# GpSimd's gather of x at the destinations waits for the table of places after 12 of 49 groups

## The chip, the cores and the metric

The kernel runs on one core of a Trainium2 chip. The metric is the device time of one execution in microseconds; the median of three runs is given. The engines are TensorE (PE; its weight loads are PEld), VectorE (DVE), ScalarE (ACT), GpSimd (POOL) and SyncE (SP); SP and ACT issue plain DMAs, GpSimd issues the indirect ones (gathers and scatters).

## What is computed

A stack of four graph layers with residuals and layer norms on 100000 nodes of 64 features and 50000 edges sorted by destination. Each layer gathers rows at the edges' sources and sums them at the destinations:

```python
edge_index = jnp.stack([src, dst])
x = _layernorm(x + _L0_gnn_ref(x, edge_index, edge_weight, ...))   # TAGConv, 5 hops, twice
x = _layernorm(x + _L1_gnn_ref(x, edge_index, ...))                # SAGE mean, then GATv2
x = _layernorm(x + _L2_gnn_ref(x, edge_index, ...))                # SAGE mean
x = _layernorm(x + _L3_gnn_ref(x, edge_index, ...))                # GAT
# a hop of L0:
msg = h[row] * norm[:, None]
h = jax.ops.segment_sum(msg, col, num_segments=N_NODES)
```

## The kernel before

The 50000 edges lie on 128 partitions with 391 edges each (T); with one spare column that makes 49 groups (NG) of eight columns (K8). One indirect DMA gathers one column: 128 rows of 64 floats. A group is eight gathers into one of six ring buffers (RING), and a sum over it on VectorE.

The opening stage prepares the hops, and this is where the change lies. Four pieces of work run side by side:

1. *xc*: GpSimd gathers the rows of x at the destinations, 49 groups of eight gathers (`xc_gpsimd`, L1109; all gathers go through the helper at L756). SP stores each group to DRAM (L1540). A group's gathers wait until the store of the group six before it has landed (L1114).
2. *The table of places*: for each node it holds the row of xc with that node, and the node's degree factor. VectorE makes one-hot blocks (L1274 to L1278), TensorE multiplies them in 31 steps of 16 small matmuls (L1185), ScalarE moves the products, and TensorE and VectorE add them up (L1158, L1225, L1228). The semaphore `tabled` stands at 16 when the last addition is done; a few VectorE instructions later the table is final.
3. *x with places*: DRAM gets a copy of x whose rows are two words longer, with the table's two values in front. x is copied in 98 blocks of 1024 nodes (DB) through three buffers, in by L1517 and out by L1526 on SP. The first 66 blocks (LATER) go out without their values, and ScalarE's queue stores these separately, 66 DMAs of 8 KB in pieces of 8 bytes (L1293). The other 32 blocks wait until VectorE has put the table's values into the buffer (`table_place`, L1300 and L1301; SP's wait is L1525).
4. *Weights* are combined by TensorE and VectorE once the table is done. The last piece of it, on VectorE at L397, waits for two DMAs (L281) that ScalarE issues behind the 66 table stores.

SP's queue is one program in order: for each group g it copies blocks 2g and 2g + 1, waits for the group's gathers, stores them (L1540), and from g = 34 on issues the loads and stores of the "dense" steps (L615, L470), the layers' work for nodes without edges, which fill gaps on the other engines. So blocks 66 to 97 belong to groups 33 to 48.

The first hop gathers from x with places; GpSimd begins it when all 98 blocks, the 66 table stores and the 49 stores of xc have landed. The hops, the dense steps and the later layers follow and are the same in both kernels.

Of the kernel before, what the change touches and what calls it, by code (L numbers as in the profile page):

```python
# [105 lines left out]
def bass_gnn_resnorm(nc, x, src, dst, edge_weight, edge_weight1, W0, b0, W1, b1, W_sl, b_sl, W_sr, Wg_l, bg_l,  # L106
# [5 lines left out]
    def sem(name, total):  # L112

        if name not in handles:
            handles[name], counted[name] = nc.alloc_semaphore(name), 0
        s = Sem(handles[name], counted[name])
        counted[name] += total
        return s
# [490 lines left out]
    def node_rows(b):  # L609

        return b * BLOCK, min(P, (N - b * BLOCK) // K8)
# [102 lines left out]
    def columns(tab, g, base=0):  # L714

        return tab[base:base + RP, :].rearrange("(p c) d -> p c d", c=C)[:, g * K8:(g + 1) * K8, :]
# [37 lines left out]
    def gather(e, tab, index, into, top):  # L754

        return e.indirect_dma_start(out=into, out_offset=None, in_=tab,  # L756
                                    in_offset=bass.IndirectOffsetOnAxis(ap=index, axis=0), bounds_check=top,
                                    oob_is_err=False)
# [230 lines left out]
    def main():  # L989
        with ExitStack() as ctx:  # L990
# [20 lines left out]
            scratch = [c[:].rearrange("p m a n -> p (m a n)")[:, i * C:(i + 1) * C] for c in cat for i in range(5)]  # L1011
            scratch += [c[:].rearrange("p m k d -> p (m k d)")[:, i * C:(i + 1) * C] for c in ybuf for i in range(7)]
            d, dnext, one, l_, dw, dc, rw, rc, rr, deg, cnt, _, r_, ipt, irest, sc = scratch[0:16]
            lf = flast
            small = sb(ctx, "small", [P, 24])
# [36 lines left out]
            tallied, tabled = sem("summed", 16), sem("added", 16)  # L1052
# [34 lines left out]
            EARLY = 17  # L1087
            FREE = 16
            PER_GROUP = 2
            LATER = PER_GROUP * (NG - FREE)  # L1090
            placed_x = sem("shares_in_bank", DB - LATER)
            SLOTS = len(hops) * NG + FREE
            LATE = (len(ups) - 1) * NG

            def early(slot):
                return (slot + 1) / SLOTS * (EARLY * DENSE_STEPS + 2 * APART)
# [12 lines left out]
            def xc_gpsimd(e):  # L1109
                e.wait_ge(*dst_in(48))  # L1110
                last_row = e.to_reg(N - 1)
                for g in range(NG):
                    i = g % RING
                    e.wait_ge(*xc_put[i](16 * (g // RING)))  # L1114
                    for k in range(K8):
                        t = g * K8 + k
                        gather(e, x, dsti[:, t:t + 1], flat(ring[i])[:, k * D:(k + 1) * D], last_row).then_inc(xc_got[i].handle, 16)
# [170 lines left out]
            def table_store(e):  # L1288
                e.wait_ge(*tv(6))
                for b in range(LATER):  # L1290
                    at, n = node_rows(b)
# [4 lines left out]
            def table_place(e, b):  # L1296
                i = b % 3
                n = node_rows(b)[1]
                e.wait_ge(*xs_out[i](16 * (b // 3)))
                e.tensor_copy(xs[i][0:n, :, 0].bitcast(I32), table[0:n, b, :, 0].bitcast(I32))  # L1300
                e.tensor_copy(xs[i][0:n, :, 1], table[0:n, b, :, 1]).then_inc(placed_x.handle, 1)  # L1301

            def flat(a):

                return a[:].rearrange("p k d -> p (k d)")[:, 0:K8 * D]
# [158 lines left out]
            with nc.Block() as block:  # L1464
                @block.gpsimd
                def _(e):
                    e.wait_ge(*iv(V["cleared"]))
                    e.iota(iot[0], pattern=[[1, C]], base=0, channel_multiplier=C).then_inc(counted_.handle, 1)
                    e.iota(iot[1], pattern=[[-1, C]], base=T, channel_multiplier=0).then_inc(counted_.handle, 1)
                    e.iota(steps_i, pattern=[[1, STEPS]], base=0, channel_multiplier=0).then_inc(counted_.handle, 1)  # L1470
                    e.iota(tnum, pattern=[[P, 4]], base=0, channel_multiplier=1).then_inc(counted_.handle, 1)
                    weights_gpsimd(e)
                    xc_gpsimd(e)
                    e.wait_ge(*table_put(16 * LATER))
                    for i in range(3):
                        e.wait_ge(*xs_out[i](16 * len(range(i, DB, 3))))
                    for i in range(RING):
                        e.wait_ge(*xc_put[i](16 * in_slots(RING, lambda g: 1)[i]))
                    for st, before in zip(in_order, [None] + in_order):
                        if st is ups[0]:  # L1480
                            for i in range(2):
                                e.wait_ge(*y_put[i](16 * (HOPS + 1) * in_slots(2, lambda g: 1)[i]))
                        elif before is not None:
                            for i in range(3):
                                e.wait_ge(*before.stored[i](16 * in_slots(3, lambda g: 1)[i]))
                        stage_gpsimd(e, st)

                @block.sync
                def _(e):
# [23 lines left out]
                    def x_in(b):  # L1513
                        i = b % 3
                        at, n = node_rows(b)
                        e.wait_ge(*xs_out[i](16 * (b // 3)))
                        e.dma_start(xs[i][0:n, :, 2:XW], x[at:at + n * K8, :].rearrange("(p k) d -> p k d", k=K8)  # L1517
                                    ).then_inc(xs_in[i].handle, 16)

                    def x_out(b):  # L1520
                        i = b % 3
                        at, n = node_rows(b)
                        e.wait_ge(*xs_in[i](16 * (b // 3 + 1)))
                        if b >= LATER:
                            e.wait_ge(*placed_x(b - LATER + 1))  # L1525
                        e.dma_start(x66_rows[at:at + n * K8, :].rearrange("(p k) d -> p k d", k=K8), xs[i][0:n, :, :]  # L1526
                                    ).then_inc(xs_out[i].handle, 16)
# [3 lines left out]
                    x_in(0)  # L1531
                    x_in(1)
                    for g in range(NG):
                        for b in range(PER_GROUP * g, PER_GROUP * (g + 1)):
                            if b + 2 < DB:
                                x_in(b + 2)
                            x_out(b)
                        i = g % RING
                        e.wait_ge(*xc_got[i](16 * K8 * (g // RING + 1)))
                        e.dma_start(columns(xc, g), flat(ring[i]).rearrange("p (k d) -> p k d", d=D)).then_inc(xc_put[i].handle, 16)  # L1540
                        steps.to(early(g - (NG - FREE) - 1))
# [157 lines left out]
                def _(e):  # L1699
# [123 lines left out]
                    e.wait_ge(*tv(6))  # L1823
                    for b in range(LATER, LATER + PER_GROUP):
                        table_place(e, b)
                    for g in range(FREE):
                        for b in range(LATER + PER_GROUP * (g + 1), min(DB, LATER + PER_GROUP * (g + 2))):
                            table_place(e, b)
# [800 lines left out]
    with nc.allow_non_contiguous_dma(reason="small weights, a few columns"):  # L2629
        main()  # L2630
# [27 lines left out]
```

## Time and profile before

| | us |
|---|---|
| median of 3 runs without a profile | 9684.37 (9683.18 to 9687.76) |
| span of the profiled execution | 11536.8 |
| first gather of xc | 18.6 |
| table of places complete | 704.5 |
| first gather of the first hop | 993.5 |

GpSimd is busy in 56% of the span, TensorE in 52%, VectorE in 45%, ScalarE in 30%. Busy times count instructions only; a gather's time is that of writing its descriptors, and the transfer runs on afterwards. A timeline row gives the start, the duration, engine, line, operation, what is written and read, how often, and in brackets the idle time before it with what ended it. "issue" stands for time in which the engine waited for nothing that the profile shows, "remote" for a release that the profile can't place.

### The profile page before, as it was taken

Reading aid. Unit: us, or ns where it says so; the run is one execution under the profiler, and the core shown is the slowest. Engines: PE = TensorE matmul, PEld = TensorE weight load, DVE = VectorE, ACT = ScalarE, POOL = GpSimd, SP = SyncE. Lnnn points to the kernel's source line nnn. Section 1 sums busy time; section 2 is a strip of 40 time slices with the busy share of each in tenths; the row PEclk is TensorE's granted clock in tenths of the full one; section 3 lists DMA queues with packets and bytes.
Section 4 is the critical chain, followed back from the end, with each engine's and each line's share of the span. In section 5 each row is a group of like instructions: output and inputs, shape, how many; then the busy total and the mean of one; then the engine's idle time right before and its main releaser. Section 6 shows DMA issues by size and latency. Waiting matters only on the chain. (4 is left out here: it accounts for less than half of the span.)

```text
span 11536.8 us, 77894 instructions
## 1 busy us (share of the span) xinstructions
PE 6016.4 (52%) x19923; PEld 3135.1 (27%) x19923; DVE 5143.6 (45%) x14388; ACT 3425.4 (30%) x6461; POOL 6415.8 (56%) x6274
## 2 busy tenths in 40 slices
PE   1354454545454993545454530069776894530376
PEld 1341222322222441222222210024222552310244
DVE  2122343423333553545454556834334883430565
ACT  0002343423342332333333320124233662210143
POOL 6405656566565546656666667666463005657455
PEclk7556777767777996777777665579887996765699
DMA  5243332212223882222222222222232552222343
GB/s 139 71 27 105 91 91 73 85 60 82 70 86 92 221 233 69 86 72 83 79 82 74 83 79 63 74 55 67 50 64 56 165 166 55 65 55 52 85 129 103
DMA packets 1079024, 1020.09 MB, mean 88 GB/s; under 512 B 646271, under 2 KB 701965, under 8 KB 1066033
## 3 DMA queue, kind: packets, MB, share of 16 engines
q1 hardware_dynamic: 805822, 882.52, 24.3%
q0 software_dynamic: 200480, 130.29, 6.8%
q10 hardware_dynamic: 72275, 2.32, 1.0%
q8 instruction: 159, 2.61, 0.1%
q14 instruction: 288, 2.36, 0.1%
HBM read 492.60 MB, written 599.31 MB: 95 GB/s over the span
## 5 line engine op out<-in xcount | busy, mean ns | idle before, releaser
L756 POOL DMA_INDIRECT gathered<-u,place_of_source x1564 | 1626.7, 1040 | 886.5 <-issue 473.1
L756 POOL DMA_INDIRECT gathered<-hop,place_of_source x1564 | 1585.8, 1014 | 907.6 <-issue 477.1
L805 DVE SCALAR_TENSOR_TENSOR sums<-sums,same_as_before,weighted 128x64 f32<-128x64 f32 x3510 | 988.5, 282 | 569.8 <-remote 383.3
L756 POOL DMA_INDIRECT gathered<-x,row_of_source x782 | 808.8, 1034 | 475.6 <-issue 251.3
L818 DVE SCALAR_TENSOR_TENSOR first_node_sum<-sums,ends_first,first_node_sum 128x64 f32<-128x64 f32 x2786 | 780.8, 280 | 183.1 <-remote 107.5
L519 PE MATMUL bank<-dense_tmp,mean 128*128 128x512 f32 x980 | 591.3, 721 | 317.2 <-remote 134.2
L756 POOL DMA_INDIRECT gathered<-in_x_dram,dst_index x392 | 395.1, 1008 | 541.6 <-DMA xc<-gathered 418.5
L2539 POOL DMA_INDIRECT out_dram<-lane_out,node_to_write x392 | 386.6, 986 | 376.6 <-ACT lane_out L2458 269.8
L756 POOL DMA_INDIRECT pair<-h_sage,row_of_source x391 | 403.1, 1031 | 318.6 <-issue 216.7
L756 POOL DMA_INDIRECT gathered<-y,place_of_source x391 | 404.8, 1035 | 289.0 <-issue 117.5
L756 POOL DMA_INDIRECT gathered<-x_with_place,src_index x391 | 394.5, 1009 | 289.3 <-issue 158.9
L519 PE MATMUL bank<-dense_a,bd_gmean 128*128 128x512 f32 x196 | 177.4, 1003 | 720.9 <-issue 332.7
L689 DVE SCALAR_TENSOR_TENSOR dense_a<-dense_a 128x512 f32<-128x512 f32 x98 | 68.0, 694 | 1066.6 <-ACT dense_b L669 673.9
L519 PE MATMUL bank<-dense_a,center 128*128 128x512 f32 x588 | 427.3, 818 | 214.5 <-issue 92.9
L756 POOL DMA_INDIRECT source_row<-x,row_of_source x391 | 401.2, 1026 | 191.5 <-issue 125.9
L530 ACT ACTIVATE dense_tmp<-bank,eps_col 128x512 f32<-128x512 f32 x490 | 330.5, 687 | 357.3 <-remote 201.0
L791 DVE TENSOR_TENSOR weighted<-gathered,bank 128x512 f32<-128x512 f32 (+1 forms) x490 | 332.9, 679 | 227.8 <-DMA gathered<-hop,place_of_source 111.5
L756 POOL DMA_INDIRECT first_sum<-head_sums,row_of_first_end x2 | 2.4, 1194 | 709.5 <-DMA head_sums<-head_sums 709.2
L2581 DVE SCALAR_TENSOR_TENSOR head_sums<-head_sums,same_as_before 128x256 f32<-128x256 f32 x780 | 378.0, 485 | 24.5
L1185 PE MATMUL bank<-conv_out,cat 128*128 128x16 f32 x992 | 210.1, 347 | 328.1 <-issue 321.9
L481 PE MATMUL bank<-g3pair,dense_yT 128*128 128x144 f32 x784 | 169.3, 377 | 405.3 <-DVE dense_yT L573 200.6
L519 PEld LDWEIGHTS bank<-dense_tmp,mean 128*128 128x128 f32 x980 | 196.2, 222 | 662.5 <-issue 222.0
(518 smaller groups left out, 15032.6 us busy)
## 6 DMA issues: line engine op xcount, KB each, us to landing
head_sums<-head_sums SPq DMA_DIRECT2D x98, 1024.0 KB
y<-conv_out SPq DMA_DIRECT2D x294, 256.0 KB
conv_out<-y SPq DMA_DIRECT2D x245, 256.0 KB
hop<-sums SPq DMA_DIRECT2D x196, 256.0 KB
turned<-rows_turned SPq DMA_DIRECT2D x196, 256.0 KB
cat<-turned SPq DMA_DIRECT2D x196, 256.0 KB
u<-conv_out SPq DMA_DIRECT2D x196, 256.0 KB
lane_raw<-x SPq DMA_DIRECT2D x196, 256.0 KB
```

Source lines behind the costliest of these rows:

```text
L481: m = e.matmul(W.bank[l][q // 2][:, q % 2 * JOINED:(q % 2 + 1) * JOINED], W.buf[name][l][:, q * P:(q + 1) * P], wts[w][:], start=True, sto ...
L519: m = e.matmul(W.bank[l][b][:, :], w, W.b(v, l), start=i == 0, stop=i == len(pairs) - 1)
L530: m = e.activation(W.b(o, l), src_ap, func, bias=v[:, 0:1], scale=scale)
L689: m = e.scalar_tensor_tensor(W.b(o, 0), W.b(o, 0), 0.01, W.b(o, 0), ALU.mult, ALU.max)
L756: return e.indirect_dma_start(out=into, out_offset=None, in_=tab, in_offset=bass.IndirectOffsetOnAxis(ap=index, axis=0), bounds_check=top, ...
L791: e.tensor_tensor(weighted[g % 2][:, 0:n, :], st.rows_of(g), over(st.weight[:, cols], D), ALU.mult).then_inc(st.weighed.handle, 1)
L805: e.scalar_tensor_tensor(s[:, k, :], b, go[:, t:t + 1], m[:, k, :], ALU.mult, ALU.add).then_inc(st.summed.handle, 1)
L818: e.scalar_tensor_tensor(h, row_, flast[:, t:t + 1], h, ALU.mult, ALU.add).then_inc(st.headed.handle, 1)
L1185: i = e.matmul(PS[5 + m // 2 % 2][:, at_:at_ + 2 * K8], one_hot[m % 2][:, s_, :], values[m % 2][:, s_, :, :].rearrange("p v k -> p (v k)") ...
L2539: e.indirect_dma_start(out=out, out_offset=bass.IndirectOffsetOnAxis(ap=scat[:, t:t + 1], axis=0), in_=W.out[0][0][:, k * D:(k + 1) * D], ...
L2581: e.scalar_tensor_tensor(s[:, k, :], b, go[:, t:t + 1], s[:, k, :], ALU.mult, ALU.add).then_inc(summed.handle, 1)
```

## The change

A constant `BEFORE_TABLE = 12` is added. GpSimd gathers groups 0 to 11 as before, then waits for `tabled(16)`, the last addition to the table, and gathers groups 12 to 48. SP copies blocks two by two with groups 0 to 11; at group 12 it copies all blocks from 24 to 65 in one go before it waits for that group's gathers; with groups 13 to 32 it copies none; from group 33 on it copies blocks 66 to 97 two by two as before.

```diff
+            BEFORE_TABLE = 12
...
                 for g in range(NG):
                     i = g % RING
+                    if g == BEFORE_TABLE:
+                        e.wait_ge(*tabled(16))
                     e.wait_ge(*xc_put[i](16 * (g // RING)))
                     for k in range(K8):
...
                     for g in range(NG):
-                        for b in range(PER_GROUP * g, PER_GROUP * (g + 1)):
+                        first_block = PER_GROUP * g if g <= BEFORE_TABLE else max(PER_GROUP * g, LATER)
+                        for b in range(first_block, LATER if g == BEFORE_TABLE else PER_GROUP * (g + 1)):
                             if b + 2 < DB:
                                 x_in(b + 2)
                             x_out(b)
```

## Rows read from the trace of the kernel before

**Rows 1.** The page: its first line, and the engines' busy times over the span.

```profile
span 11536.8 us, 77894 instructions
...
PE 6016.4 (52%) x19923; PEld 3135.1 (27%) x19923; DVE 5143.6 (45%) x14388; ACT 3425.4 (30%) x6461; POOL 6415.8 (56%) x6274
```

**Rows 2.** Busy time by stretch: from:to, length, engines (instructions), granted clock, DMA share, GB/s.

```profile
140.00:404.00 264.00, 19.13 (x101) 28.80 (x102) 8.64 (x12) 1.55 (x8) 202.15 (x204) 0.50 0.64 175
404.00:461.00 57.00, 3.91 (x21) 5.76 (x20) 0.00 (x0) 0.00 (x0) 43.49 (x43) 0.50 0.14 25
461.00:488.00 27.00, 3.03 (x15) 4.16 (x16) 3.08 (x5) 0.20 (x2) 0.00 (x0) 0.50 0.01 1
488.00:705.00 217.00, 210.38 (x983) 208.16 (x983) 81.60 (x113) 19.78 (x72) 0.00 (x0) 0.50 0.00 1
705.00:820.00 115.00, 21.42 (x96) 14.74 (x96) 13.53 (x55) 0.00 (x0) 0.00 (x0) 0.50 0.94 6
```

**Rows 3.** Timeline of VectorE: table steps 3, 4, 10 and 31, the last addition.

```profile
136.62 0.29 DVE L1274 TENSOR_TENSOR same_lane<-bank,weighted 128x128 f32<-128x128 f32 x1 [10.61 <-remote]
203.47 0.29 DVE L1274 TENSOR_TENSOR same_lane<-bank,weighted 128x128 f32<-128x128 f32 x1 [63.97 <-remote]
...
499.76 0.29 DVE L1274 TENSOR_TENSOR same_lane<-bank,weighted 128x128 f32<-128x128 f32 x1 [3.94 <-PE bank L1185]
...
671.54 0.29 DVE L1274 TENSOR_TENSOR same_lane<-bank,weighted 128x128 f32<-128x128 f32 x1 [4.69 <-PE bank L1185]
...
703.71 0.83 DVE L1228 TENSOR_TENSOR conv_out<-conv_out,bank 128x392 f32<-128x392 f32 x1 [2.72 <-PE bank L1158]
```

**Rows 4.** Timeline: GpSimd's last gather ahead of its long wait, and TensorE after it.

```profile
459.19 1.09 POOL L756 DMA_INDIRECT gathered<-in_x_dram,dst_index  x1 [0.30 <-issue]
...
473.59 0.19 PE L1185 MATMUL bank<-conv_out,cat 128*128 128x16 f32 x1 [2.62 <-issue]
...
487.59 12.13 PE L1185 MATMUL bank<-conv_out,cat 128*128 128x16 f32 x56 [0.52 <-issue]
```

**Rows 5.** GpSimd: its gathers of xc by line, and its timeline at three waits.

```profile
L756 POOL DMA_INDIRECT gathered<-in_x_dram,dst_index x392 | 395.1, 1008 | 541.6 <-DMA xc<-gathered 418.5 <-issue 117.6 <-DMA dst_index<-in_dst_dram 5.5
...
116.10 1.00 POOL L756 DMA_INDIRECT gathered<-in_x_dram,dst_index  x1 [33.31 <-DMA xc<-gathered]
...
827.40 1.00 POOL L756 DMA_INDIRECT gathered<-in_x_dram,dst_index  x1 [367.12 <-DMA xc<-gathered]
...
993.54 1.08 POOL L756 DMA_INDIRECT gathered<-x_with_place,src_index  x1 [43.70 <-issue]
```

**Rows 6.** SP's timeline: two stores of xc one group apart, and the tail.

```profile
207.27 0.43 SPq L1540 DMA_DIRECT2D xc<-gathered  x1
...
215.98 0.43 SPq L1540 DMA_DIRECT2D xc<-gathered  x1
...
820.50 0.33 SPq L1526 DMA_DIRECT2D x_with_place<-x_and_sums  x1
...
823.85 0.43 SPq L1540 DMA_DIRECT2D xc<-gathered  x1
...
989.41 0.53 SPq L1540 DMA_DIRECT2D xc<-gathered  x1
```

**Rows 7.** The table stores by source line, and two rows of the timeline behind them.

```profile
L1293 ACTq DMA_DIRECT2D x_with_place<-conv_out x66: 594/1304/2770, 722.7 to 813.0; - x66
...
814.58 1.84 ACTq L281 DMA_DIRECT2D lpair<-s_lin  x2
...
820.09 0.06 DVE L397 MEMSET t_v<- 128x1 f32 x1 [65.85 <-DMA lpair<-s_lin]
```

**Rows 8.** Timeline in the first hop: TensorE's transposes and ScalarE's copy of their bank.

```profile
1207.58 0.60 PE L1311 MATMUL bank<-ident,sums 128*128 128x128 f32 x4
...
1219.47 0.58 ACT L1322 COPY rows_turned<-bank 128x512 f32<-128x512 f32 x1 [10.11 <-remote]
```

**Rows 9.** Waits of GpSimd over the span: total, times, longest.

```profile
POOL gathered L756 <- DVE weighted L791: 826.7, 105, 22.6
```

## The prediction

> **What bounds the kernel now.** I read the spans first, then the busy table by stretches of the opening stage, then the table loop on VectorE and TensorE, and last the queues that decide when the first hop starts. The profiled execution lasts 11536.8 us [rows 1]; the median of the runs without a profile is 9684.37 us. So profiling adds 1852 us, or 19%, and the first question of this case is which stalls of the trace belong to those 1852 us. The change touches only what lies ahead of the first hop's first gather, which starts at 993.54 [rows 5]. After that point the work, the slots of the dense steps and the ring are the same, so I count a shift of that start one for one in the end of the kernel.
>
> Before 993.54 two chains meet. GpSimd gathers 392 times at 1.008 us and a gap of 0.30 us (117.6 of "issue" over 392) [rows 5], so 1.30 us a gather and 10.4 us for a group of eight. TensorE and VectorE build the table of places in 31 steps. Their pace has two levels: the third step starts at 136.62, the fourth only at 203.47, but from the tenth (499.76) to the last (671.54) 21 steps take 171.78 us, 8.18 each [rows 3]. While GpSimd gathers, TensorE manages 101 matmuls in 264 us; once it has stopped, 983 in 217 us [rows 2]. The idle time ahead of the single matmuls is "issue", which no other engine's work explains [rows 4]. The table's last addition ends at 703.71 + 0.83 = 704.5 [rows 3].
>
> Then comes a tail. ScalarE issues 66 small table stores from 722.7 to 813.0 and behind them, at 814.58, the two lpair DMAs; VectorE is let go at 820.09 [rows 7]; only then can it place table values in block 66, for which SP's queue has waited, and SP goes on at 820.50 [rows 6]. That is 116 us after the table. SP then takes until 989.41 for 32 blocks of x, 16 stores of xc and the dense steps' loads, 169 us [rows 6]. GpSimd has stood still for 367.12 us and then again for 43.70 us [rows 5]. So this tail is bound by SP, and the gathers in it (10 groups) are hidden.
>
> **Are the slow table steps real?** Everything hangs on this. If they are, gathers cost the table some 300 us and the change gives them back. Three things say they belong to the profile. First, the held-up matmuls carry no wait: in a step of 16, only the first waits and only the last signals, yet each is held. Second, the hold outlives the gathers: the last gather starts at 459.19, but at 473.59 TensorE still issues single matmuls 2.6 us apart, and it runs freely only from 487.59, when 56 follow in 12.13 us [rows 4]. In those 27 us the DMA engines' share is 0.01 [rows 2], so nothing of the gathers is left to contend with; a queue of records that drains would look like this. Third, the first hop shows the same from the other side: TensorE runs its four transposes at 1207.58, within a microsecond; ScalarE, which copies their bank, starts at 1219.47 after 10.11 us put down to no engine [rows 8]. So what is late is the news of finished instructions, in a queue with many other entries.
>
> The Trainium skill, NOTIFIC — the notification-queue block, section 7.1, states that the block which writes such records holds back its producers rather than lose a record inside it, so that an engine can be slowed by its own trace. By that rule the table would be ready early in an unprofiled run and the change would gain nothing from it; no row here shows that block itself. The Trainium skill, SBUF — State Buffer, section on the two separate sides, says that only the port pair of GpSimd and VectorE is contended and TensorE waits for no one there; the late end in rows 4 agrees that it is no storage port.
>
> The sizes allow it: 306 us of table (below) and the 826.7 us that GpSimd waits for VectorE's products in all stages [rows 9] are 1133 of the 1852 us. They do not prove it: the gap of 0.30 us, times GpSimd's 6274 instructions [rows 1], is 1882 us, which would fill the difference as well. That is the first rival.
>
> **The change, part by part.**
>
> *The table without slow steps.* From the third step (136.62) there are 28 steps of 8.18 us, 229 us, to the last at 365.7, and 33.0 us from there to the end of the additions (671.54 to 704.5) [rows 3]: 398.7 us, against 704.5 in the trace, a difference of 306 us. In the forecast this holds before and after the change alike; the new wait doesn't move the table.
>
> *The wait.* In the after kernel GpSimd has done 12 groups early: 48 gathers resume at 116.10 [rows 5] and end at 116.1 + 48 x 1.30 = 178.5. Then it waits for the table, 220 us in the forecast. Behind the waiting instruction stand 37 groups, 296 gathers, and all of the hops; on SP the stores of xc 12 to 48 wait for them, and behind those the last 32 blocks and the dense loads.
>
> *Copies moved on SP.* At group 12 SP issues blocks 24 to 65 without stopping. A block takes half of 215.98 - 207.27 = 8.7 us [rows 6], 4.4 us, so 42 blocks take 183 us: from about 183 to 366, before the table at 399. Cover 33 us; beyond it the ring of six groups (62 us) still covers. Cost: nothing.
>
> *After the table.* SP reaches block 66 when group 32 has been gathered and stored: 21 groups x 10.4 = 218 us, plus some 5 us from a gather's end to the next store (an estimate: the store of 823.85 frees the gather of 827.40, 3.5 us later [rows 5, 6]). Before, SP reached it 116 us after the table. So this point comes 218 + 5 - 116 = **107 us later**. The 115 us in which GpSimd idled during the table stores are used now, but the tail that VectorE's late release opened was hiding only ten groups, and now there are 37. From block 66 on, the queue is the same, 169 us [rows 6], against 16 x 10.4 = 166 us of gathers, so both end together.
>
> *Bounds.* The gather's period without a profile is not shown. If the gap of 0.30 us vanished, 21 groups x 8 us = 168, and the shift is 168 + 5 - 116 = +57 us. If SP's 169 us held waits that vanish instead, its 16 groups would need only 16 x 8.7 = 139 us, GpSimd's 166 would bind, and the shift is 107 + 27 = +134. I take 107, by the row as it stands. Gathers now run beside the table stores, which no row shows together: the stores alone load the DMA engines to 0.94 [rows 2], gathers alone to 0.14; at worst 115 us x 0.08 of excess plus 11 stores of 256 KB at the 175 GB/s of the copies' stretch [rows 2], 9 + 16 = 25 us, at best nothing because the ring covers it. I take nothing and keep 25 for the upper end. A gain from this has no cause.
>
> Sum for runs without a profile: 9684 + 107 = **9791 us** (+1.1%).
>
> Against the profiled execution itself the sum has the other sign, and that is my check. There the slow steps stay: the table's fourth step starts at about 178.5 + 27 (as 459 to 487 in rows 4) = 205, 27 steps later 426, plus 33 is 459 instead of 704.5; then 218 + 5 + 169 gives 851 (459 + 392) for the first hop instead of 993.5. The profile of the changed kernel would be about 142 us shorter (11395 us) while the runs get longer.
>
> **Rivals.** *The slow steps are real* (0.18). For it: the trace shows them plainly, and the gap of 0.30 us can explain the whole difference to the median. Against it: the three signs above, and that a gap which vanished everywhere would turn in part into longer waits for VectorE's products [rows 9]. Then the table comes some 245 us earlier, less the 107 us: a gain of 140 us, 9544 us; with gathers of 1.0 us, 57 - 220 = -163, 9521 us (there the slow stretch before ends some 25 us earlier too). It decides from the point at which more than 107 of the 245 us are real. *Part of them is real* (0.11): a third to a half of those 245 us, 82 to 122, so that the two sides about cancel: 9669 to 9709 us. *The table stores and gathers hinder one another* so that the ring runs dry: +134 + 25, 9843 us; this and the faster gathers (9741 us) are the ends of the forecast's own case (0.71), 9741 to 9843.
>
> **How the numbers follow.** A measurement of this kernel can tell about 0.2%, 19 us, from no change. Forecast 0.71, all slower; the middle case 0.11, of which most within 0.2%; the real case 0.18, faster. That gives slower 0.72, same 0.10, faster 0.18. The range leaves out the real case and takes in the middle one: 9662 to 9850.
>
> **What would show it.** In the changed kernel's profile: 96 gathers, the last near 178; a GpSimd wait until about 459; steps of 8.2 us from about 205 on; no stop of SP at block 66; the first hop near 851; and a median above the old one although the span is shorter. Wrong steps would show so: if the median falls, the slow steps are real; if table steps stay slow with GpSimd idle, the copies cause them and not the gathers; if GpSimd stops for xc stores after the table, the DMA engines are the bound.

## The result and the profile after

The median rose from 9686.07 us (four runs, 9683.18 to 9690.51) to 9816.63 us (four runs, 9814.78 to 9825.93): a ratio of 1.0135, 95% interval 1.0123 to 1.0147, or **+131 us**. The profiled execution of the changed kernel took 9816.52 us with a span of 9814.8, so its trace stands for the runs as it is. That of before did not: the execution behind [rows 1] was a disturbed one, since the same kernel profiled again (the first experiment) spans 9696.3 us. Figures of before without a group come from that second profile.

The page of the changed kernel, its first line, the busy times, and the group of the xc gathers (busy us, mean ns | idle us before them, and what ended it), which answer to [rows 1, 5]:

```profile
span 9814.8 us, 77895 instructions
...
PE 5932.9 (60%) x19923; PEld 3143.4 (32%) x19923; DVE 5107.7 (52%) x14388; ACT 3426.4 (35%) x6461; POOL 6453.9 (66%) x6274
...
L756 POOL DMA_INDIRECT gathered<-in_x_dram,dst_index x392 | 397.1, 1013 | 343.9 <-DVE conv_out L1231 200.2
```

Busy times are those of before within a few per cent; no work was added or saved. The stretches of [rows 2] in the changed kernel (columns as there):

```profile
140.00:404.00 264.00, 233.65 (x1085) 226.42 (x1085) 94.89 (x156) 19.98 (x72) 49.17 (x50) 0.50 0.53 129
404.00:461.00 57.00, 7.07 (x36) 5.40 (x36) 3.38 (x16) 0.00 (x0) 43.59 (x45) 0.50 1.24 60
461.00:488.00 27.00, 0.00 (x0) 0.00 (x0) 0.60 (x7) 0.00 (x0) 20.91 (x21) 0.50 0.72 58
488.00:705.00 217.00, 44.83 (x90) 18.94 (x90) 14.08 (x51) 23.51 (x44) 166.24 (x167) 0.56 0.42 113
705.00:820.00 115.00, 71.34 (x207) 34.74 (x208) 40.34 (x115) 53.15 (x108) 85.59 (x83) 0.81 0.47 135
```

In the first line TensorE now runs 1085 matmuls in 264 us, against 101 in [rows 2]; that looks like the gain the change could be after, until one sees that the second profile of before has the same number (below). The price is in the fourth line: from 488 to 705 TensorE works 45 us, VectorE 14, and GpSimd gathers without a pause (167 gathers in 217 us). In the second profile of before the first hop starts within that stretch, and TensorE works 116 us and VectorE 56 in it.

The changed kernel's timeline, one fence for each queue in turn. GpSimd at its two stops and at the first hop:

```profile
103.38 0.99 POOL L756 DMA_INDIRECT gathered<-in_x_dram,dst_index  x1 [19.78 <-DMA xc<-gathered]
...
365.70 1.20 POOL L756 DMA_INDIRECT gathered<-in_x_dram,dst_index  x1 [200.21 <-DVE conv_out L1231]
...
758.71 0.99 POOL L756 DMA_INDIRECT gathered<-x_with_place,src_index  x1 [4.63 <-issue]
```

VectorE: the 31 table steps by line (durations in ns, first and last start), the last addition, and the release that answers to [rows 7]:

```profile
L1277 DVE TENSOR_TENSOR same_lane<-bank,weighted x31: 282/291/293, 102.8 to 332.5; 128x128 f32<-128x128 f32 x31
...
364.62 0.81 DVE L1231 TENSOR_TENSOR conv_out<-conv_out,bank 128x392 f32<-128x392 f32 x1 [2.72 <-PE bank L1161]
...
477.20 0.06 DVE L397 MEMSET t_v<- 128x1 f32 x1 [61.91 <-DMA lpair<-s_lin]
```

SP: the end of the copies in one go, the 21 stores that it then waits for, block 66, and the last store of xc, which answer to [rows 6]:

```profile
365.14 0.66 SPq L1529 DMA_DIRECT2D x_with_place<-x_and_sums  x1
377.55 208.53 SPq L1544 DMA_DIRECT2D xc<-gathered  x21
...
586.79 0.63 SPq L1529 DMA_DIRECT2D x_with_place<-x_and_sums  x1
...
755.64 0.33 SPq L1544 DMA_DIRECT2D xc<-gathered  x1
```

The table is complete at 365.4. Of GpSimd's 49 groups 37 are left, and 365.7 + 37 x 10.4 = 750.5; eight microseconds later the first hop starts (the last gather ends at 754.1, and the last store of xc has to land). VectorE's release at 477.2, which was the point that set the tail of before, now comes 110 us before SP has any use for it.

### The profile page after: what moved, and what is told of

It is laid out like the page before. It is cut to its first block and busy times, and to the rows that moved or that the text cites. A ratio compares the mean times of both kernels' runs of the same rounds, so it can differ in the third digit from the quotient of the medians.

```text
span 9814.8 us, 77895 instructions
## 1 busy us (share of the span) xinstructions
PE 5932.9 (60%) x19923; PEld 3143.4 (32%) x19923; DVE 5107.7 (52%) x14388; ACT 3426.4 (35%) x6461; POOL 6453.9 (66%) x6274
## 5 line engine op out<-in xcount | busy, mean ns | idle before, releaser
L756 POOL DMA_INDIRECT gathered<-in_x_dram,dst_index x392 | 397.1, 1013 | 343.9 <-DVE conv_out L1231 200.2
L519 PE MATMUL bank<-dense_tmp,mean 128*128 128x512 f32 x980 | 561.6, 696 | 36.4 <-ACT dense_tmp L528 36.1
L756 POOL DMA_INDIRECT pair<-h_sage,row_of_source x391 | 403.8, 1033 | 220.5 <-issue 118.2
L519 PE MATMUL bank<-dense_a,w 128*128 128x512 f32 x196 | 164.9, 936 | 399.9 <-DVE dense_b L689 399.9
L2409 PE MATMUL bank<-ident,heads 128*128 128x128 f32 x1568 | 359.0, 276 | 9.3 <-DVE heads L2592 5.9
L2410 PE MATMUL bank<-ident,head_sums 128*128 128x128 f32 x1568 | 356.1, 274 | 0.0
```

What stands on the lines that cost most here:

```text
L519: m = e.matmul(W.bank[l][b][:, :], w, W.b(v, l), start=i == 0, stop=i == len(pairs) - 1)
L2409: e.matmul(to, o[:, at_], ident[:], start=True, stop=False, is_transpose=True)
L2410: m = e.matmul(to, s[:, at_], ident[:], start=False, stop=True, is_transpose=True)
```

## The experiments

Two numbers are followed through all of them: the start of the first hop, and how long GpSimd stands still between its first gather (18.5) and that start, stops under 2 us left out. Each kernel's median is set against that of before on the same chip.

| kernel | GpSimd's stops, us | first hop at | median against before |
|---|---|---|---|
| before, second profile | 19.1 + 44.0 + 3.8 + 38.1 = 105.0 | 637.8 | +4 (1.0002, 0.9991 to 1.0012) |
| changed, as timed first | 19.8 + 200.2 + 4.6 = 224.6 | 758.7 | +131 (1.0135, 1.0123 to 1.0147) |
| changed, again | 19.1 + 200.5 + 5.3 = 224.9 | 759.3 | +125 (1.0125, 1.0108 to 1.0142) |
| wait alone | 19.5 + 199.8 + 4.5 = 223.8 | 757.8 | +123 (1.0130, 1.0113 to 1.0147) |
| order alone | 19.6 + 146.4 + 4.7 = 170.7 | 705.1 | +68 (1.0073, 1.0056 to 1.0089) |
| wait after 18 groups | 19.6 + 136.6 + 5.2 = 161.4 | 694.7 | +66 (1.0066, 1.0049 to 1.0083) |
| wait after 24 groups | 19.2 + 74.4 + 15.9 = 109.5 | 643.4 | +9 (1.0009, 0.9999 to 1.0019) |
| changed, lpair early | 19.1 + 200.6 + 4.6 = 224.3 | 758.8 | +128 (1.0126, 1.0109 to 1.0143) |
| before, lpair early | 19.1 + 24.8 + 35.7 = 79.6 | 612.0 | -21 (0.9979, 0.9969 to 0.9988) |
| and places ahead | 19.4 + 3.7 + 2.0 + 52.4 = 77.5 | 609.4 | -24 (0.9978, 0.9968 to 0.9989) |
| and stores shared | 19.0 + 26.6 + 5.7 + 35.8 = 87.1 | 619.3 | -8 (0.9993, 0.9984 to 1.0003) |
| and four buffers | 16.9 + 26.9 + 7.0 = 50.8 | 585.2 | -43 (0.9952, 0.9935 to 0.9969) |
| and both | 17.5 + 27.6 = 45.1 | 577.1 | -58 (0.9939, 0.9923 to 0.9956) |

Column three less column two is 532 to 535 in every row: 18 us to the first gather and some 515 us for 392 gathers at 1.31 us. So GpSimd's pace is the same in all kernels, and the first hop moves by what GpSimd stands still. The medians follow its shift within 11 us, in each row on the upper side. From the first hop to the end the profiled executions take 9058.5 us in before and 9056.1 in the changed kernel, and 9053 to 9079 in all thirteen rows: nothing behind the first hop grew by more than that scatter. "And" in the last four rows means in addition to the early lpair DMAs; "both" is places ahead with four buffers.

**The kernel before, profiled again** (no edit).

> The kernel before, unchanged, profiled a second time. Theory (the slow table steps belonged to that one profiled execution): the profile has a span within 0.5% of its run time of about 9686 us; the table steps take 6.8 to 8.5 us while GpSimd gathers, the table is complete at about 365 us as in the profile of the changed kernel, SP's queue stands at block 66 until about 116 us later (481), and the first hop starts at about 481 + 169 + 4 = 654. Rival (the slow steps are real for this order of work): the table is again complete only near 700 and the first hop starts near 990, whatever the span. Second rival (profiling always stretches this kernel, but not the changed one): the span is again near 11500 us.

The theory held, except for the tail: the first hop came at 637.8 and not near 654, since 169 us were counted for a stretch that takes 150 here. The second profile of before: first line, the stretches that answer to the first and the fourth of [rows 2], the table steps by line, and the timelines of VectorE (the last addition, its release) and GpSimd.

```profile
span 9696.3 us, 77894 instructions
...
140.00:404.00 264.00, 233.09 (x1084) 226.16 (x1084) 94.69 (x155) 19.97 (x72) 202.18 (x203) 0.50 0.68 168
...
488.00:705.00 217.00, 116.01 (x298) 52.76 (x298) 55.94 (x169) 79.48 (x155) 133.40 (x131) 0.74 0.53 152
...
L1274 DVE TENSOR_TENSOR same_lane<-bank,weighted x31: 280/291/292, 103.1 to 332.7; 128x128 f32<-128x128 f32 x31
...
364.86 0.83 DVE L1228 TENSOR_TENSOR conv_out<-conv_out,bank 128x392 f32<-128x392 f32 x1 [2.72 <-PE bank L1158]
...
483.15 0.06 DVE L397 MEMSET t_v<- 128x1 f32 x1 [66.86 <-DMA lpair<-s_lin]
...
490.64 0.99 POOL L756 DMA_INDIRECT gathered<-in_x_dram,dst_index  x1 [43.98 <-DMA xc<-gathered]
...
637.77 1.24 POOL L756 DMA_INDIRECT gathered<-x_with_place,src_index  x1 [38.08 <-issue]
```

Here 203 gathers and 1084 matmuls share 264 us; in [rows 2] it was 204 gathers and 101 matmuls. The 31 steps take from 103.1 to 332.7, in the changed kernel, where the gathers stop at 165.5, from 102.8 to 332.5. So gathers cost the table nothing here, and there was nothing to win by stopping them. The tail of before, on SP:

```profile
386.48 0.55 SPq L1517 DMA_DIRECT2D x_and_sums<-in_x_dram  x1
483.57 0.33 SPq L1526 DMA_DIRECT2D x_with_place<-x_and_sums  x1
...
633.57 0.62 SPq L1540 DMA_DIRECT2D xc<-gathered  x1
```

SP waits 96 us at block 66, goes on 118 us after the table (365.7), and needs 150 us to its last store of xc; GpSimd has ended its groups at 599.7 and waits 38 us for SP. That SP binds at the end of before, and GpSimd at the end of the changed kernel, is the whole matter.

**The changed kernel again** (no edit), beside before on one chip.

> The changed kernel, unchanged, beside the kernel before on one chip. Theory (the loss is GpSimd's standing still ahead of the first hop, one for one): GpSimd stood 105 us there in the second profile of before (19.1 + 44.0 + 3.8 + 38.1) and 225 us in the changed kernel (19.8 + 200.2 + 4.6), so the time is 120 us above before, give or take 5. Rival (something behind the first hop is slower too): 130 us or more above before on the same chip, with the first hop only 121 us later.

+125 us, its interval 105 to 138; the first hop 121.5 us later. Within 5 us, the first hop explains it. The interval by itself does not exclude the rival's 130 and more; the profiles do so within their scatter (from the first hop on, 2 us less than before in the first, 8 us more in the second). The 131 of the first measurement has an interval of 119 to 142, and no run separates its further 10 us from nothing.

**The wait alone.**

```diff
                     i = g % RING
+                    if g == 12:
+                        e.wait_ge(*tabled(16))
```

> Only the wait of GpSimd after group 12, with the old order on SP. Theory: SP stands at the store of group 12 until the table, then goes at the pace of the gathers, so block 66 is again 21 x 10.4 + 5 = 223 us after the table; the small table stores of ScalarE wait for blocks 26 to 65, which come at that pace too, and the lpair DMAs stand behind them, so VectorE lets SP go some 10 us later than in the changed kernel: a loss of 107 to 140 us, 9793 to 9826. Rival (the copies in one go hide much and the wait alone costs far more): over 9860. Rival (the wait is free): 9686.

+123 us. VectorE is let go at 592.0 and SP goes on at 592.4, 6 us later than in the changed kernel, and it costs nothing, since GpSimd's 37 groups set the end. So the copies in one go neither help nor harm once the wait is there.

**The order alone.** The new order on SP, no wait on GpSimd.

> Only the new order on SP (blocks 24 to 65 in one go at group 12), no wait on GpSimd. Theory (the loss is the groups left after the table, at 10.4 us each, less what the tail hid): the ring of six lets GpSimd gather up to group 18 and then it stands until the burst ends at about 365, so 15 groups are left before block 66: 365 + 15 x 10.4 + 5 = 526 against 481, a loss of about 45 us, 9731 us. Rival (the burst costs nothing and the wait alone makes the loss): within 10 us of before, 9686. Rival (the burst makes the loss, by crowding the DMA queues): about 9817 as in the changed kernel.

+68 us: more than the 45 expected, and neither rival. The mechanism was right (the ring fills at 18 groups, and GpSimd stands 146 us because its stores queue behind the copies), the size was not.

```profile
374.25 1.00 POOL L756 DMA_INDIRECT gathered<-in_x_dram,dst_index  x1 [146.38 <-DMA xc<-gathered]
```

From there on the time is GpSimd's alone: 374.25 + 31 x 10.4 = 696.7, and the first hop comes at 705.1. I had counted 15 groups to block 66 and then the tail of before, the way the prediction counts; but the 16 groups behind block 66 are bound by GpSimd as well.

**The wait after 18, and after 24 groups** (`BEFORE_TABLE = 18` and `= 24`).

> The whole change with 18 groups ahead of the wait instead of 12. Theory (the loss is GpSimd's standing still): it stands 137 us at the wait (from 228 to 365), 161 in all against 105 in before, first hop at 365 + 31 x 10.4 + 7 = 695 against 638, and the time is 52 to 62 us above before. By the working on record, which starts from SP's arrival at block 66: 15 groups after the table, 365 + 156 + 5 = 526 against 484, 42 us above before.

> The whole change, but with 24 groups ahead of the wait instead of 12. Theory: 9 groups are left before block 66, 365 + 9 x 10.4 + 5 = 464, which is before VectorE lets SP go at 481, so the loss is gone: 9676 to 9700 us. Rival (gathers beside the table really slow it, in runs too): 12 more groups of gathers beside the table delay it by some 5 to 15 us a step and the time stays above 9740. Rival (the loss is a fixed cost of the wait or of the burst): about 9817.

The two kernels' GpSimd timelines at the wait, first 18, then 24:

```profile
364.24 1.21 POOL L756 DMA_INDIRECT gathered<-in_x_dram,dst_index  x1 [136.61 <-DVE conv_out L1231]
```

```profile
364.33 1.20 POOL L756 DMA_INDIRECT gathered<-in_x_dram,dst_index  x1 [74.39 <-DVE conv_out L1231]
...
643.40 0.99 POOL L756 DMA_INDIRECT gathered<-x_with_place,src_index  x1 [15.88 <-issue]
```

With 18 the first hop came at 694.7 (expected 695) and the median 66 us above before (52 to 62 expected, interval 47 to 80); the prediction's working would have given 42, which the interval excludes. With 24 the wait of 74 us takes the place of stops that before has anyway (44.0 + 3.8, and 22 of its last 38), the first hop is 5.6 us later, and the time 9 us above before with an interval of -1 to 18: the loss is gone, as expected, but for at most these. Twelve more groups beside the table (12 against 24) made it no later: the wait ends at 364.3 with 24 and at 365.7 with 12.

**The release of VectorE, in the changed kernel and in before.** The two lpair DMAs go out after 24 of ScalarE's 66 table stores:

```diff
             def table_store(e):
                 e.wait_ge(*tv(6))
                 for b in range(LATER):
...
+                    if b == 24:
+                        weights_spread_linear(e)
...
                     table_store(e)
-                    weights_spread_linear(e)
```

> The changed kernel with the same early issue of the two lpair DMAs. Theory (in the changed kernel GpSimd works through its 37 groups without a stop, and nothing waits for VectorE's release): no change against the changed kernel, within 5 us, first hop again near 758 us. Rival (VectorE's release sets the end in the changed kernel as well): 50 us faster than the changed kernel.

> The kernel before with the two lpair DMAs issued after 24 of ScalarE's 66 table stores and not behind them. VectorE is let go at about 426 us and not at 483. Theory (ScalarE's stores hold the next thing too): SP leaves block 66 at about 426 but stops again near block 70, because VectorE's first dense step needs ScalarE, which issues table stores until 480; the first hop comes 5 to 20 us earlier, 9681 to 9696 us. Rival (the release of VectorE alone sets the tail): the tail of 154 us starts 57 us earlier, about 9645 us. Rival (GpSimd sets the end anyway): 9701, no change.

VectorE is let go at 420 in both, 57 to 63 us earlier. In the changed kernel nothing follows: 758.8, and 9819.0 us against the 9815.1 of the changed kernel on the same chip. In before it is worth 21 us, a little over the 5 to 20 expected for the theory and far from the rival's 57. The theory's reason shows on VectorE, ScalarE and SP of before with the early lpair DMAs:

```profile
420.39 0.06 DVE L397 MEMSET t_v<- 128x1 f32 x1 [4.26 <-DMA lpair<-s_lin]
...
483.05 0.69 DVE L689 SCALAR_TENSOR_TENSOR dense_a<-dense_a 128x512 f32<-128x512 f32 x1 [56.42 <-ACT dense_b L669]
```

```profile
416.57 60.63 ACTq L1295 DMA_DIRECT2D x_with_place<-conv_out  x42
477.30 0.58 ACT L454 COPY dense_xT<-bank 128x512 f32<-128x512 f32 x1 [115.32 <-issue]
```

```profile
450.20 0.56 SPq L1519 DMA_DIRECT2D x_and_sums<-in_x_dram  x1
484.58 0.34 SPq L1528 DMA_DIRECT2D x_with_place<-x_and_sums  x1
```

ScalarE's first dense copy starts 0.1 us after its last table store; VectorE sits in the dense step that needs it, with the places of block 70 behind that step in its program; and SP sits at block 70 from 450.8 to 484.6. One wait was taken away, and the next began 30 us further on and lasted until 63 us after the release.

**Places ahead.** The dense steps of the opening stage start six groups later on VectorE and in SP's loads (`behind(g)` in place of `early(g)`), and are caught up by its end.

> The kernel before with the early lpair DMAs, and with the dense steps of the opening stage started six groups later and caught up by its end, on VectorE and in SP's loads, so that VectorE places table values for about 12 blocks while ScalarE still issues table stores. Theory: SP goes on at about 426 without a second stop and needs 139 to 154 us, GpSimd's stops at 447 and 477 us vanish and it ends its last group near 551, first hop at 570 to 590 instead of 638: 50 to 65 us faster, 9636 to 9651 us. Rival (the dense steps that are caught up hold VectorE and SP as much as is won): 9690 to 9705 us.

-24 us: 50 to 65 were expected, and by the rival no gain; it lies between the two, and within the noise it is what the early lpair DMAs give alone. SP's stores of xc, two blocks apart, in this kernel:

```profile
445.91 0.43 SPq L1547 DMA_DIRECT2D xc<-gathered  x1
...
460.08 0.60 SPq L1547 DMA_DIRECT2D xc<-gathered  x1
...
473.49 0.43 SPq L1547 DMA_DIRECT2D xc<-gathered  x1
...
506.23 0.43 SPq L1547 DMA_DIRECT2D xc<-gathered  x1
...
514.26 0.43 SPq L1547 DMA_DIRECT2D xc<-gathered  x1
```

The second stop is gone, but beside ScalarE's table stores, which last to 486, two blocks take 13.4 to 14.2 us, against 8.0 once these have ended; what was won in the stop was lost in the pace. GpSimd ended its groups at 557 and waited 52 us for SP.

**Stores shared.** SP issues the table stores of blocks 40 to 65 while it stands ahead of block 66, ScalarE the other 40.

> The kernel before with the early lpair DMAs, and with 26 of the 66 table stores (blocks 40 to 65) issued by SP while it stands ahead of block 66, so that ScalarE issues 40. Theory (the second stop at block 70 lasts as long as ScalarE issues stores, at 1.4 us each): ScalarE is done at about 384 + 40 x 1.4 + 3 = 443 instead of 483, the stop at block 70 ends there, the first hop comes 30 to 40 us earlier than with the early lpair DMAs alone (612): 572 to 582 us, and the time is 50 to 60 us under before. Rival (the stores are bound by the DMA engines, not by the queue that issues them): they end near 480 whoever issues them and the time stays 20 us under before.

My theory fell. The stores by line and queue (ns: least, median, most; first and last start), against x66, 1321 ns, 384.0 to 476.4 on the one queue of before:

```profile
L1295 ACTq DMA_DIRECT2D x_with_place<-conv_out x40: 599/2283/4262, 383.1 to 471.2; - x40
L1295 SPq DMA_DIRECT2D x_with_place<-conv_out x26: 592/2597/3539, 385.9 to 447.9; - x26
```

Each queue slows to 2.3 to 2.6 us a store, and from the first start to the last it is 88 us instead of 92. In the changed kernel the one queue of ScalarE needs 87 (383.6 to 470.3), so the 4 us are within what one queue varies. SP, busy with its share, goes on at 452.2 and not at 420.8 as with the early lpair DMAs alone. Worse, VectorE, which waits for the lpair DMAs behind 24 of them, is let go at 449.8 and not at 420, so the gain shrinks to 8 us, within the interval of none. The Trainium skill, DMA: Bandwidth & Descriptors, section on issuing engines not being separate DMA queues, states that starting transfers from several engines at once saves only the sequencers' time to initiate them; this run agrees, with 88 us from two queues against 87 and 92 from one.

**Four buffers** for the blocks of x instead of three, with the early lpair DMAs, and with places ahead as well.

```diff
+            xs.append(sb(ctx, "x_and_sums3", [P, K8, XW])[:])
...
-                i = b % 3
+                i = b % 4
...
-                        e.wait_ge(*xs_out[i](16 * (b // 3)))
+                        e.wait_ge(*xs_out[i](16 * (b // 4)))
```

> The early lpair DMAs (e5_pair_early), and four buffers instead of three for the blocks of x. Theory (SP's tail consists of a block's way out: with three buffers the load of block b + 2 waits for the store of block b - 1 to land, 4.0 us a block): a block takes 2.5 to 3 us, the 28 blocks behind the second stop (484) take 85 to 100 us with the dense steps' loads instead of 123, GpSimd ends its groups near 575 as without the fourth buffer, first hop at 580 to 590 instead of 612: 20 to 30 us under e5_pair_early, 40 to 50 us under before. Rival (a block's pace is that of the DMA engines): 4 us a block as before, no gain over e5_pair_early.

> The same four buffers with the dense steps started six groups later as well (e7_places_ahead). Theory: SP is through near 570, GpSimd ends its groups near 556 and binds with it, first hop at 565 to 580 instead of 609: 30 to 40 us under e7_places_ahead, 55 to 70 us under before. Rival (beside ScalarE's table stores a block takes 6.5 to 7 us whatever the buffers, and the dense steps that are caught up take the rest): within 10 us of e7_places_ahead, some 25 us under before.

-43 and -58 us: both theories held, and the second kernel, at 9632.53 us against 9690.13 (0.9939, 0.9923 to 0.9956), is faster than both kernels of the case. Every fourth block on SP in it, beside the table stores:

```profile
421.21 0.32 SPq L1534 DMA_DIRECT2D x_with_place<-x_and_sums  x1
...
434.91 0.60 SPq L1534 DMA_DIRECT2D x_with_place<-x_and_sums  x1
...
448.82 0.60 SPq L1534 DMA_DIRECT2D x_with_place<-x_and_sums  x1
```

Four blocks take 13.7 and 13.9 us, 3.5 us each where a block took 6.9 with three buffers: beside the stores a block's way is longer, but more blocks can be under way at once. The program says how many: ahead of the store of block b, SP asks for the load of block b + 2, and with three buffers that load waits until the store of block b - 1 has landed, so the stores go one by one; with four it waits for that of block b - 2, so two are on their way, and 6.9 / 2 is 3.45. From 420 to 470 the DMA engines move 203 GB/s, against 109 with places ahead and three buffers, while the table stores take 105 us from first to last start against 98. GpSimd ends its groups at 549.6 after a single stop of 17.5, and waits 27.6 us for SP.

## Why the prediction came out

The forecast was 9791 us, +107; measured +131 and, again, +125. Point by point:

- **The slow table steps belong to the disturbed execution: right.** They carried the sign of the forecast. Three signs in [rows 2, 4, 8] spoke for it, and the second profile of before settles it: 1084 matmuls beside 203 gathers. No run shows that the news of finished instructions was late in a queue, as the prediction concludes from [rows 8].
- **"Profiling adds 1852 us": wrong.** The changed kernel and before, profiled again, each span what they take. So recording does not slow this kernel as a rule; one execution was slow. The rule I cited for it (the Trainium skill, NOTIFIC — the notification-queue block, section 7.1, that an engine can be held back by its own records) may describe that one execution, but the other profiles recorded as many instructions without it, and no run shows what held that one. This cause stays open. The step that failed with it is the check "against the profiled execution itself": I expected a span near 11395 us and the first hop near 851, and saw 9814.8 and 758.7.
- **Table without slow steps at 398.7: 33 us too late.** The third step starts at 112.9 and not at 136.62, the time at which the disturbed execution had it (24 us), and up to the tenth a step takes 6.83 us, not 8.18 (9 us); the table is complete at 365.4 (365.7 in before). The shift does not hang on it, since both ends of the sum start from the table.
- **The wait, 220 us: 200.2,** with the 12 groups done at 165.5 instead of 178.5. GpSimd's earlier stop was 19.8 us and not the 33.31 of [rows 5].
- **Copies in one go cost nothing: right.** They end at 365.8, with the table, and without them the time is the same (wait alone). Of the cover of 33 us 12 were left, since SP then waits until 377.55 for the gathers of group 12; the ring was not needed.
- **Block 66 at table + 223 against table + 116: right,** 586.8 - 365.4 = 221 and 483.6 - 365.7 = 118, a shift of 103.
- **"From block 66 on, the queue is the same, 169 us": the term that was mis-sized.** In before SP needs 150 us from block 66 to its last store of xc, not the 169 of [rows 6]; in the disturbed trace one store of the dense steps alone started after a gap of 13.9 us, in which SP waited for ScalarE's copy of what it stores, and the second profile has no such gap. In the changed kernel the same stretch takes 169 us, because there it is GpSimd's: 16 x 10.4 = 166, as the bounds say ("GpSimd's 166 would bind", +134). Block 66 is 103 us later, the stretch behind it 19 longer; the last store of xc comes 122 us later and the first hop 121. I had the right alternative among the bounds, with SP's own need put at 139 where 150 was measured, and took the row of a trace that I had just called unreliable. So the forecast names the right cause, GpSimd's groups left after the table, and is 14 us short in the first hop's shift (107 against 121); the 4 to 10 us between that shift and the medians stay unexplained. The two rows of the gap, on SP in the disturbed trace:

```profile
915.95 0.01 SPq L1540 DMA_DIRECT2D xc<-gathered  x1
929.82 0.32 SPq L470 DMA_DIRECT2D x<-dense_out  x1
```

- **Table stores and gathers hinder each other: no.** In the changed kernel the gathers beside the stores, from 384 to 476, start 1.30 us apart, as in before, and no gather waits for a store of xc after the table. The 25 us kept for this took a DMA share of 1 for the most there can be; from 404 to 461 it is 1.24.
- **The gap of 0.30 us between gathers: kept.** It stands in undisturbed profiles (118.2 us over 392 in before), so the rival in which it vanished, and the +57 that went with it, had no ground.
- **The rivals.** "The slow steps are real" asked for 9544 or 9521 us and "part of them" for 9669 to 9709: both fall with the second profile. What decided between them was not in the trace of before at all; a second profile of the same kernel would have.

## What to carry to other kernels

When a profiled execution is 19% longer than the runs, its stalls are suspect before its durations are: profile again and compare, and above all do not take a tail's length from it. Before an engine is made to wait, add up what it still has to do before the next stage: here 37 groups of 10.4 us after the table, a sum that needs nothing but GpSimd's own timeline and gives 751 us, with 758.7 measured, where the walk along SP's queue came out 14 us short in the shift. And where a wait is taken away, look up what stands next in the same engine's program; the release of VectorE came 63 us earlier and gave 21.

## What the runs showed of the hardware

- Two queues that issued stores in 8-byte pieces at once were no faster than one: from first to last start of 66 stores it was 92 us (before) and 87 us (changed) from ScalarE's queue, 88 us from ScalarE's and SP's together.
- Beside these stores a block's copy took 6.9 us with three buffers and 3.5 with four, against 4.0 with three and no stores; the gathers kept their pace of 1.30 us.
- GpSimd's gathers left TensorE alone in this stage: 1084 matmuls in 264 us beside 203 gathers, 1085 beside 50. One execution showed 101 beside 204, at the same granted clock of 0.50; what held TensorE in it is not known.
